# Attention scores from half-precision parts, and the last batch's squares, gate products and dots moved from attention to feed-forward

## The reference, cut to what the change touches

The program is four layers one after the other: a transformer block in hyperbolic space, a recurrent layer (GRU) over 512 steps, and two mixture-of-experts layers. The change lies in the first, with 4 batches, 512 tokens, 256 features and 16 heads of 16.

## Time and profile before

| | |
|---|---|
| time, median of 3 runs | 2170.01 us (2169.8 to 2170.39) |
| the profiled execution | 2170.76 us, span 2169.0 us |
| TensorE busy | 2019.2 us (93%) |
| VectorE busy | 1574.6 us (73%) |
| ScalarE busy | 849.3 us (39%) |
| attention, first score product to last | 105.7 to about 295 us |
| 150 to 195 us: TensorE, VectorE, ScalarE busy | 42.76, 24.75 and 31.18 us of 45 |
| 300 to 334 us: TensorE, VectorE, ScalarE busy | 11.85, 27.44 and 10.07 us of 34 |
| 350 to 520 us: TensorE, VectorE, ScalarE busy | 125.50, 115.84 and 98.00 us of 170 |

### The profile page before, as it was taken

One profiled execution on the slowest core, in us unless ns is written; L12 is line 12 of the kernel. 1 busy time (PEld: TensorE's weight loads), 2 busy tenths in 40 slices (PEclk: granted clock), 3 DMA queues, 4 the chain that ended last, 5 costly groups with the idle time before them and its releaser, 6 DMA issues. The chain is left out here.

```text
span 2169.0 us, 77700 instructions
## 1 busy us (share of the span) xinstructions
PE 2019.2 (93%) x31917; PEld 1593.1 (73%) x31917; DVE 1574.6 (73%) x8601; ACT 849.3 (39%) x2988; POOL 0.2 (0%) x4
## 2 busy tenths in 40 slices
PE   5799866876999999999999999999899999899998
PEld 2423235765888888888888888888777777678887
DVE  5776486667888888888888888887765555665665
ACT  3377655464333333333333333333222122356664
POOL 0000000000000000000000000000000000000000
PEclk9899988995555555555555555555799999999999
DMA  2100100000000000000000000000100000021320
GB/s 106 37 1 1 40 1 27 1 1 17 9 13 14 9 14 14 9 14 13 13 9 14 14 9 14 4 4 4 40 0 1 1 1 1 1 78 40 116 78 40
DMA packets 25596, 44.58 MB, mean 21 GB/s; under 512 B 4244, under 2 KB 17172, under 8 KB 24984
## 3 DMA queue, kind: packets, MB, share of 16 engines
q1 hardware_dynamic: 25240, 39.62, 5.5%
HBM read 37.52 MB, written 2.10 MB: 18 GB/s over the span
## 5 line engine op out<-in xcount | busy, mean ns | idle before, releaser
L1837 PE MATMUL gate_sums<-x_parts,w_x_parts 128*128 128x64 bf16 x2304 | 272.7, 230 | 3.2 <-DVE x_parts L1932 3.2
L1910 ACT ACTIVATE reset_factors<-gate_sums 128x8 f32<-128x8 f32 x512 | 93.3, 182 | 422.0 <-PE gate_sums L1860 422.0
L1860 PE MATMUL gate_sums<-kept_parts,u_parts 128*128 128x4 f16 x6144 | 245.7, 168 | 0.0
L1860 PE MATMUL gate_sums<-state_parts,u_parts 128*128 128x4 f16 x6144 | 242.1, 167 | 0.0
L1860 PEld LDWEIGHTS gate_sums<-kept_parts,u_parts 128*128 128x128 f16 x6144 | 203.4, 105 | 19.8
L1860 PEld LDWEIGHTS gate_sums<-state_parts,u_parts 128*128 128x128 f16 x6144 | 210.8, 105 | 0.0
L1860 PE MATMUL gate_sums<-reset_terms,u_parts 128*128 128x4 f16 x4096 | 190.9, 169 | 3.9 <-DVE reset_terms L1992 1.1
L1860 PE MATMUL gate_sums<-fresh_terms,u_parts 128*128 128x4 f16 x4096 | 191.7, 169 | 2.1 <-DVE fresh_terms L2005 1.2
L1860 PEld LDWEIGHTS gate_sums<-fresh_terms,u_parts 128*128 128x128 f16 x4096 | 148.9, 105 | 54.6 <-DVE fresh_terms L2005 2.4
L1860 PEld LDWEIGHTS gate_sums<-reset_terms,u_parts 128*128 128x128 f16 x4096 | 148.1, 105 | 43.5 <-DVE reset_terms L1992 10.6
L1915 ACT ACTIVATE fresh_factors<-gate_sums 128x8 f32<-128x8 f32 x512 | 93.2, 182 | 213.4 <-PE gate_sums L1860 213.4
(11 more groups left out here) (484 smaller groups left out, 4387.4 us busy)
## 6 DMA issues: line engine op xcount, KB each, us to landing
e_weights_raw<-in_l SPq DMA_DIRECT2D x16, 1024.0 KB, 7.4
next_weights<-in_l SPq DMA_DIRECT2D x28, 256.0 KB, 2.7
x_tokens<-in_x SPq DMA_DIRECT2D x1, 2048.0 KB, 8.6
qkv<-in_l SPq DMA_DIRECT2D x2, 1024.0 KB, 6.2
next_raw<-in_l SPq DMA_DIRECT2D x2, 1024.0 KB, 6.9
out_t<-xt SPq DMA_DIRECT2D x2, 1024.0 KB, 3.9
w_ada_sb<-in_l SPq DMA_DIRECT2D x1, 1536.0 KB, 11.9
xt<-in_l SPq DMA_DIRECT2D x2, 768.0 KB, 6.5
```

Of the source, the lines that this page charges most:

```text
L1837: pe.matmul(gate(half, g)[:, :, m, :], Wx[:, wp, k, w], XP[:, half, xp, k, :].rearrange("p (t b) -> p t b", b=B), start=(m + k + wp + xp = ...
L1860: mm = pe.matmul(out[:, m, :], U[:, u, k, w], columns[:, k, :], start=False, stop=last, skip_group_check=True)
L1910: act.activation(F3[:, s % 2, :, :, 2], gate(half, 1)[:, t, :, :], ACT.Sigmoid, scale=1.0 / SUMS).then_inc(r_ready, 1)
```

```diff
-        QT = sb("q_t", [P, 2, 2, S])
-        KT = sb("k_t", [P, 2, 2, 2, S])
+        QT = sb("q_t", [P, 2, 2, 2, S], F16)
+        KT = sb("k_t", [P, 2, 2, 2, 2, S], F16)
+        HEAD_SCALE = 2.0 ** 8
...
-        def turn_at(i):
-            return 8 if i == 0 else 4
+        def turn_of(i, n):
+            slots = (8, 10, 11, 13) if i == 0 else (4, 6, 7, 8)
+            return slots.index(n) if i + 1 < B and n in slots else None
...
-                    for r in (2 * half, 2 * half + 1):
-                        rows = slice(32 * r, 32 * r + 32)
-                        mm = pe.matmul(bank(2 * (m % 3) + r % 2), KT[rows, i % 2, hg % 2, hg // 2, kt * P:kt * P + P],
-                                       QT[rows, i % 2, hg // 2, :], start=True, stop=True)
+                    for p, (k_part, q_part) in enumerate(PRODUCTS):
+                        for r in (2 * half, 2 * half + 1):
+                            rows = slice(32 * r, 32 * r + 32)
+                            mm = pe.matmul(bank(2 * (m % 3) + r % 2), KT[rows, k_part, i % 2, hg % 2, hg // 2, kt * P:kt * P + P],
+                                           QT[rows, q_part, i % 2, hg // 2, :], start=(p == 0), stop=(p == 2), skip_group_check=True)
...
+                act.wait_ge(mask_ready, 3)
                 for j in range(NT):
                     act.wait_ge(qk_turned, j + 1)
-                    act.activation(QT[:, 0, :, j * P:j * P + P], bank(j, 0, D)..., ACT.Copy).then_inc(q_copied, 1)
+                    for e in range(2):
+                        act.activation(KT[:, 0, 0, e, :, j * P:j * P + P], bank(4 + j, D, 2 * D)...,
+                                       ACT.Copy, scale=mask[:, e:e + 1]).then_inc(k_high, 1)
+                    act.activation(QT[:, 0, 0, :, j * P:j * P + P], bank(j, 0, D)...,
+                                   ACT.Copy, scale=HEAD_SCALE).then_inc(q_high, 1)
...
-                def copy_k(i, j):
-                        ins = dve.tensor_scalar(KT[:, i % 2, e, :, j * P:j * P + P], ..., mask[:, e:e + 1], None, ALU.mult)
-                def copy_q(i, j):
-                    dve.tensor_copy(QT[:, i % 2, :, j * P:j * P + P], ...).then_inc(q_copied, 1)
+                def high_qk(i, j):
+                    dve.wait_ge(qk_turned, i * NT + j + 1)
+                    for e in range(2):
+                        dve.tensor_scalar(KT[:, 0, i % 2, e, :, j * P:j * P + P], turned_k(i, j), mask[:, e:e + 1], None, ALU.mult
+                                          ).then_inc(k_high, 1)
+                    dve.tensor_scalar(QT[:, 0, i % 2, :, j * P:j * P + P], turned_q(i, j), HEAD_SCALE, None, ALU.mult).then_inc(q_high, 1)
+                def low_qk(i, j):
+                    tile = slice(j * P, j * P + P)
+                    dve.wait_ge(k_high, 2 * (i * NT + j + 1))
+                    for e in range(2):
+                        ins = dve.scalar_tensor_tensor(KT[:, 1, i % 2, e, :, tile], turned_k(i, j), mask[:, e:e + 1],
+                                                       KT[:, 0, i % 2, e, :, tile], ALU.mult, ALU.subtract)
+                    ins.then_inc(k_copied, 1)
+                    dve.wait_ge(q_high, i * NT + j + 1)
+                    dve.scalar_tensor_tensor(QT[:, 1, i % 2, :, tile], turned_q(i, j), HEAD_SCALE, QT[:, 0, i % 2, :, tile],
+                                             ALU.mult, ALU.subtract).then_inc(q_copied, 1)
...
                 for j in range(NT):
                     scale_qk(0, j)
-                    if j:
-                        copy_k(0, j - 1)
-                copy_k(0, NT - 1)
+                    if j > 1:
+                        low_qk(0, j - 2)
+                for j in range(NT - 2, NT):
+                    low_qk(0, j)
...
-                    if g in (12, 13):
-                        part_w(g - 10)
+                    if g in (9, 12):
+                        part_w(2 + (g == 12))
...
-                    if i + 1 < B and 0 <= n - turn_at(i) + 4 < NT:
-                        scale_qk(i + 1, n - turn_at(i) + 4)
+                    if i + 1 < B and 0 <= n - (4 if i == 0 else 0) < NT:
+                        scale_qk(i + 1, n - (4 if i == 0 else 0))
...
-                    if i + 1 < B and 0 <= n - turn_at(i) < NT:
-                        copy_k(i + 1, n - turn_at(i))
-                        copy_q(i + 1, n - turn_at(i))
-                        scale_v(i + 1, n - turn_at(i))
+                    if turn_of(i, n) is not None:
+                        high_qk(i + 1, turn_of(i, n))
+                        low_qk(i + 1, turn_of(i, n))
+                        scale_v(i + 1, turn_of(i, n))
...
                 for j in range(NT):
                     add_bias(i, j)
-                    square_rows(i, j)
-                for j in range(NT):
-                    gain(i, j)
-                for j in range(NT):
-                    dots(i, j)
... feed_forward, ScalarE
+                act.wait_ge(ff_in[0], 16)
+                act.activation(W1[0][:], F1, ACT.Copy).then_inc(w_high, 1)
                 for i in range(B):
...
-                    if i == 0:
-                        act.wait_ge(ff_in[0], 16)
-                        act.activation(W1[0][:], F1, ACT.Copy).then_inc(w_high, 1)
... feed_forward, VectorE
+                def square_last(j):
+                    dve.scalar_tensor_tensor(JKV[:, j, :], XU[:, LAST + j, :], 1.0, XU[:, LAST + j, :], ALU.mult, ALU.mult,
+                                             accum_out=C[:, 9, LAST + j:LAST + j + 1]).then_inc(last_squared, 1)
...
                         if n == 0:
+                            dve.wait_ge(last_squared, NT)
                             rest.ask_length()
+                            for j in range(NT):
+                                gain_last(j)
                         elif n == 1:
                             dve.wait_ge(w_high, 2)
                             dve.tensor_tensor(W2[1][:], F2, W2[0][:].bitcast(F32), ALU.subtract).then_inc(w_low, 1)
+                            for j in range(2):
+                                dots_last(j)
                         elif n == 2:
+                            for j in range(2, NT):
+                                dots_last(j)
+                            dve.wait_ge(last_dotted, 2 * NT)
                             rest.ask_gained()
...
+                for j in range(NT):
+                    square_last(j)
                 for i in range(B):
                     if i == 0:
                         dve.wait_ge(w_high, 1)
```

More of the change, by code:

```diff
@@ L718, in attend @@
             sem("qk_scaled"), sem("qk_turned"), sem("q_copied"), sem("k_copied"), sem("v_scaled"))
+        q_high, k_high = sem("q_high"), sem("k_high")
         scores_mm, probs_ready, pv_mm = sem("scores_mm"), sem("probs_ready"), sem("pv_mm")
@@ L882, in between @@
                         turn_o(i - 1, n)
-                    if i + 1 < B and 0 <= n - turn_at(i) < NT:
-                        turn_qk(i + 1, n - turn_at(i))
+                    if turn_of(i, n) is not None:
+                        turn_qk(i + 1, turn_of(i, n))
                     if i and n in (10, 11):
@@ L925, in square_o @@
                     act.activation(SQ(i, j), OV(i, j).rearrange("p h d -> p (h d)"), ACT.Square).then_inc(o_sq, 1)
+                act.wait_ge(mask_ready, 3)
                 for j in range(NT):
                     act.wait_ge(qk_turned, j + 1)
-                    act.activation(QT[:, 0, :, j * P:j * P + P], bank(j, 0, D).rearrange("p (c t) -> p c t", c=2), ACT.Copy
-                                   ).then_inc(q_copied, 1)
+                    for e in range(2):
+                        act.activation(KT[:, 0, 0, e, :, j * P:j * P + P], bank(4 + j, D, 2 * D).rearrange("p (c t) -> p c t", c=2),
+                                       ACT.Copy, scale=mask[:, e:e + 1]).then_inc(k_high, 1)
+                    act.activation(QT[:, 0, 0, :, j * P:j * P + P], bank(j, 0, D).rearrange("p (c t) -> p c t", c=2),
+                                   ACT.Copy, scale=HEAD_SCALE).then_inc(q_high, 1)
                 for g in range(G):
@@ L937, in _ @@
                         act.activation(PR[:, m % 4, :, :], PS[:, 2 * (m % 3):2 * (m % 3) + 2, :], ACT.Exp,
-                                       scale=1.0 / math.sqrt(HD)).then_inc(probs_ready, 1)
+                                       scale=1.0 / (math.sqrt(HD) * HEAD_SCALE ** 2)).then_inc(probs_ready, 1)
                     if g == 1:
@@ L997, in clear_v, with turned_k, turned_q @@
                     dve.wait_ge(v_cleared, 2 * half + 2)
-                def copy_k(i, j):
+                def turned_k(i, j):
+                    return bank(k_bank(i, j), D, 2 * D).rearrange("p (c t) -> p c t", c=2)
+                def turned_q(i, j):
+                    return bank(q_bank(i, j), 0, D).rearrange("p (c t) -> p c t", c=2)
+                def high_qk(i, j):
                     dve.wait_ge(qk_turned, i * NT + j + 1)
-                    n = k_bank(i, j)
```

(36 more changed lines are left out.)

## The result

The changed kernel took 2167.29 us (median of 11 runs, 2163.93 to 2170.63) against 2170.54 us for the kernel before (median of 11 runs): a ratio of 0.9983 with a 95% interval of 0.9976 to 0.9991. It is faster by 0.17%, some 4 us, where 14 us were forecast; the time lies inside the range of the prediction (2142 to 2169 us), close to its upper end.

The account below looks back on a forecast made before the run. TensorE was taken as attention's limit, with ScalarE's exponentials as floor. Gains of 14 and 5 us less 5 and 2 us gave 12 us, plus 2 us for steps with transposes: 2156 us, range 2142 to 2169.

Parts of the forecast that it names:

- shorter score products: Attention: three half-precision products cut a step's scores from 1.14 to about 0.97 us, say 14 us over 64 steps.
- 2 us added for the steps with transposes: Attention: 2 us more gain added for the steps with transposes, after the other terms had summed to 12 us.
- given back by VectorE in attention: Turned tiles of batches 1 to 3: three more VectorE passes each; TensorE waits about 1 us, five times, 5 us lost.
- later start of batch 0: Start of attention: batch 0 starts 2 us later, counted as a loss.
- the moved work: Last batch's squares, gate products and dots moved from attention's end into feed-forward, weight copy first: net gain 5 us.
- the feared blocking: Attention scores: row groups block, only two overlap, 1.35 us a step, 13 us more, total 2185 us; slower 0.08.
- ScalarE leaves little more to win: Attention: behind the shorter scores, ScalarE's exponentials, 2 x 1.02 us a step, leave little more to win.
- the end of attention: Last batch's squares, gate products and dots stand alone on the path, four squares of 0.42 us included: 6.5 us saved.
- The weight copy: Placed first, it saves 1.5 us more, beside the work moved from the end of attention.
- Feed-forward's first batch: In feed-forward the moved work delays VectorE beside TensorE and returns about 3 us of the gain.

## Why the prediction was wrong in size

**The main cause.** The change makes TensorE's score products 22 us shorter (87.4 to 65.0 us busy), but hands VectorE 36 more passes in the attention loop and lengthens its chain ahead of the loop, and VectorE already decided when some steps went on. With these passes left out, and TensorE's work as it was, the kernel took 2154.2 us against 2167.3 us; attention took 179.3 us instead of 187.5, and the stretch ahead of the first score product 6.9 instead of 8.8. So about 10 us of the gain were given back to the passes, and the whole change was worth 0.17%.

**The forecast, term by term.** No single term carries the difference. The terms, in us, as forecast and as the profiled executions show them:

| term | forecast | measured |
|---|---|---|
| shorter score products, with 2 us added for the steps with transposes | -16 | -14.6 |
| given back by VectorE in attention | +5 | +8.2 |
| later start of batch 0 | +2 | +1.2 |
| end of attention and feed-forward's first batch | -5 | -1.2 |
| rest of feed-forward | 0 | -0.3 |
| from the start of attention to the end of feed-forward | -14 | -6.7 |
| work that is the same: ahead of attention, in the recurrent layer, behind it | 0 | +1.2, -0.8, +1.9 |
| the whole execution | -14 | -4.4 |

Two steps failed by more than 3 us each: what VectorE gives back, priced at 5 us and worth 8.2 us, and the moved work, priced at a net gain of 5 us and worth 1.2 us. Some 2 us more went to the granted clock behind the recurrent layer.

**Shorter score products: right in direction, and near in total partly by luck.** Forecast was 0.97 us for the scores of a step, measured 0.84 (from 1.14). The four row groups did overlap, as the trace before let one infer, and the feared blocking, 1.35 us a step, did not come. The plain step fell from 2.65 to 2.35 us, which over 64 steps would be 19 us. Over attention the forecast was 16 us; without the low passes attention is 14.6 us shorter than before (193.9 to 179.3). Too small a gain for a step and too many steps that gain nearly cancelled. No run shows the 2 us for the steps with transposes by itself.

**What VectorE gives back: the first failed step.** The prediction priced one wait, that of the shared bank of turned queries and keys, at 1 us, five times. The trace of the changed kernel shows it, five times and 4.0 us in all, and without the low passes it is gone; two of the three passes of a tile took 0.48 us, not 0.42. It left out what else stands in VectorE's queue behind the passes. The copy of the finished outputs holds the one bank that the next value products need; TensorE waited for it 6.5 us before and 11.2 us after, and 8.1 us of that stayed without the low passes. The longest of these waits, 4.2 us in step 4, does not come from passes in the loop, as none stands ahead of it. TensorE already waited at this copy before the change, so what it saved in the steps ahead only made it wait longer, and the copy started 2.55 us later than before, because the loop, and VectorE's queue with it, started 2.45 us later. Shortly behind this wait the clock was at half for 3.4 us. Steps 0 to 8 took 23.3 us after 21.9 us, counted from the first exponential. With four of these copies made by ScalarE and all low passes in place the kernel took 2162.1 us (ratio to the kernel before 0.9953, the changed one 0.9983): attention 181.0 us, 6.5 us less, and five of the 6.5 us came from steps 0 to 8, the wait and the low clock behind it together. The Trainium skill, "TensorE: Matmul & The Clock Gate", in the table at its top, lists VectorE's queue as strictly first in, first out; the trace agrees, as the copy of step 4, for which TensorE waits, runs only once the reductions and the split ahead of it are done.

**"ScalarE leaves little more to win": wrong for most of attention.** The exponentials were taken for the floor. With one score product instead of three and no low passes attention took 168.1 us, 19.4 us below the changed kernel, with the same 128 exponentials. One product alone gave 8.7 us, no passes alone 8.2 us: TensorE and VectorE pace different steps. Both runs with one product had a mean granted clock of 0.89 in attention instead of 0.95, so their figures hold at that clock only. Only steps 16 to 24 came down to the floor there: with both cuts they took 16.4 us, and their sixteen exponentials are 1.02 us each.

**Start of batch 0: 2 us forecast.** The stretch grew by 1.2 us. Another 1.2 us by which the loop starts later in the trace lies ahead of all that was changed; that point lay between 98.0 and 99.5 us in the traces of the other kernels too.

**The moved work: the second failed step, net 5 us forecast, about 1 us measured.** Taken singly: the end of attention became 4.2 us shorter, not 6.5. The four squares had hardly been on the path; they filled waits for the output products, 2.3 us of which now stand open. The weight copy gave 1.6 us, as forecast. Feed-forward's first batch returned 4.6 us instead of 3: VectorE's gate products and dots stand ahead of its first split of the hidden rows, and TensorE waits for these splits 7.3 us instead of 1.4. With the move undone the kernel took 2168.3 us (ratio 0.9988, the changed one 0.9983, with intervals that overlap).

**The clock, in the sum only as a little more gain on the scores.** The move alone on the kernel before made it slower, 2174.1 us (ratio 1.0014). In its trace the loss is 4.8 us in one untouched stretch of feed-forward, where TensorE had a mean granted clock of 0.89 instead of 0.95, that is, more of the stretch at 1.2 GHz instead of 2.4. The changed kernel had 0.95 there, but paid elsewhere: after the last product of the recurrent layer the clock stayed at half for 11.8 us, before the change for 7.6 us; 4.2 us more at half speed are worth about 2 us, an estimate. The two windows, before and changed:

```profile
1537.69:1545.33 7.64, 4.73 (x25) 1.60 (x23) 3.33 (x18) 1.24 (x2) 0.00 (x0) 0.50 0.56 188
```

```profile
1531.41:1543.20 11.79, 8.14 (x36) 4.51 (x35) 4.71 (x31) 2.83 (x4) 0.00 (x0) 0.50 0.55 180
```

This is not a chance of one trace. From that product to the end the two kernels with f32 scores took 631.3 us each, with 7.6 and 8.2 us at half clock first; the six with half-precision scores took 633.0 to 633.7 us, with 11.8 to 13.3 us. The instructions there are the same in all eight.

**What stays open.** Why the clock rises later behind the recurrent layer in every kernel with half-precision scores, and why it fell more often in feed-forward with the move alone than with the whole change, was not isolated; the feed-forward instructions are the same in the latter two. The diff also spreads the turned tiles over other steps, moves their scaling, and moves two splits of the recurrent layer's weights from steps 12 and 13 to 9 and 12; no run took these back, so their share in the 14.6 us is not known.

## What to carry to other kernels

When one engine is relieved in a pipelined loop, list for each step which engine's queue releases it last, and ask of every operation added to another queue what stands behind it there, not only what it feeds: here the longest waits, 11.2 us in all, were for a copy that the change did not touch. Where such a copy empties a bank that the next product needs, a few of them can go to an engine with slack: four on ScalarE took the kernel from 2167.3 to 2162.1 us. The Trainium skill, "TensorEngine Tiling (Array Packing)", section "PSUM Bottleneck", advises to use both ScalarE and VectorE to empty PSUM where tiling has made the products fast; this measurement agrees. Work moved out of a serial end is only won if it fills a gap of its engine at the new place: look for the first wait on that engine there, and count as gain only operations that did not already run inside a wait. Look at the granted clock of each run before its difference is put down to the edit.

## What the runs showed of the hardware

- Half-precision products of 32 rows and 512 columns, three in turn in each of four row groups, twelve in all, took 0.84 us; the f32 form of the same scores, eight records, took 1.14 us, both at full clock.
- After a wait of 4.2 us in attention and 0.9 us of products TensorE's clock was at half for 3.4 us; twelve score products took 1.48 us there instead of 0.84, and the value products 1.83 us instead of 1.07.
- A change in the order of short work moved TensorE's granted clock in stretches that were not touched: 0.89 against 0.95 over 110 us of feed-forward cost 4.8 us, more than the moved work was worth.
- Relieving two engines that pace different steps brought 19.4 us in attention, where the two single cuts brought 8.2 us (clock 0.94) and 8.7 us (clock 0.89; 0.89 also with both).
